# Packing the block and slot numbers of nine run groups into one word

**Profiler page.** The page is one execution under the profiler, slowest core; times in us unless marked ns, Lnnn a source line. Parts: engine busy times, 40 slices in busy tenths (PEclk is TensorE's granted clock), DMA queues, the critical chain, the costliest instruction groups (busy, mean ns, idle before and its releaser), DMA issues.

```text
span 13460.3 us, 190510 instructions
## 1 busy us (share of the span) xinstructions
PE 10049.8 (75%) x68184; PEld 8385.9 (62%) x68289; DVE 7977.4 (59%) x13503; ACT 3712.3 (28%) x6670; POOL 6403.0 (48%) x6626
## 2 busy tenths in 40 slices
PE   6973678677576887655688878877888788898444
PEld 5743567667572333554688778877887788644333
DVE  7674555455367888666677656665666566501334
ACT  2510311303107775332321142114211421154000
POOL 1777757777754775000145504550455045401776
PEclk8876889889798999887899989998999899999555
DMA  1000676666563333225788778877887787775222
GB/s 56 4 3 18 226 228 188 207 182 195 176 178 88 106 106 92 77 75 172 240 291 265 210 249 271 258 210 249 270 259 211 247 273 249 245 300 245 53 53 56
DMA packets 1073025, 2382.12 MB, mean 177 GB/s; under 512 B 199212, under 2 KB 385888, under 8 KB 1045028
## 3 DMA queue, kind: packets, MB, share of 16 engines
q0 software_dynamic: 354208, 926.60, 24.9%
q10 hardware_dynamic: 403392, 811.55, 17.1%
q1 hardware_dynamic: 314564, 632.22, 13.2%
HBM read 1211.29 MB, written 1158.47 MB: 176 GB/s over the span
## 4 chain that ended last, share of the span: by engine, by line
PE 41%; POOL 25%; issue 18%; DVE 8%; DMA 6%; ACT 2%; DVEq 1%; ACTq 0%; POOLq 0%; SPq 0%
PE ps L2058 16%; PE ps L2037 15%; POOL list L742 6%; POOL list_f L742 6%; POOL rows_work L763 6%; POOL rows_work L774 5%; PE ps L2148 5%; POOL rows_work L798 2%; DMA rows_work<-near 2%; DMA rows_work<-messages_R,rows_R 1%; DMA rows_work<-messages_F,rows_R 1%; PE ps L1969 1%; PE ps L2050 1%; DVE rows_work L1512 1%; DVE rows_work L1531 1%
## 5 line engine op out<-in xcount | busy, mean ns | idle before, releaser
L2037 PE MATMUL ps<-H,onehot 128*128 x23760 | 3329.5, 299 | 990.5 <-issue 751.9
L798 POOL DMA_INDIRECT rows_work<-messages_F,rows_R x1890 | 1824.5, 965 | 4271.2 <-DMA messages_F<-rows_work 2582.4
L2037 PEld LDWEIGHTS ps<-H,onehot 128*128 128x128 f32 x23760 | 3143.0, 210 | 1090.9 <-issue 1042.5
L2058 PE MATMUL ps<-rows_work,onehot 128*128 128x128 f32 (+1 forms) x15840 | 2152.0, 286 | 308.7 <-DMA rows_work<-messages_F,rows_R 245.0
L937 ACT CAST onehot<-rows_work 128x512 f32<-128x512 uint8 x1980 | 1222.7, 618 | 4015.4 <-PE ps L2037 2963.6
L2058 PEld LDWEIGHTS ps<-rows_work,onehot 128*128 128x128 f32 x15840 | 2027.6, 199 | 388.1 <-issue 361.1
L1512 DVE TENSOR_TENSOR rows_work<-ps,list_words 128x512 f32<-128x512 f32 x2160 | 1483.2, 688 | 869.2 <-PE ps L2037 865.4
L1520 DVE TENSOR_TENSOR onehot<-ps,list_words 128x512 f32<-128x512 f32 x1980 | 1356.0, 687 | 767.8 <-PE ps L2058 728.6
L763 POOL DMA_INDIRECT rows_work<-rel_table,rows_F x832 | 786.7, 946 | 971.1 <-DMA rel_table<-list_words 717.8
L1969 PE MATMUL ps<-rows_work,onehot 128*128 128x132 f32 (+1 forms) x3520 | 698.5, 361 | 724.1 <-DVE rows_work L1370 526.1
L798 POOL DMA_INDIRECT rows_work<-messages_R,rows_R x1080 | 1021.0, 945 | 386.2 <-issue 253.7
(11 more groups left out here) (350 smaller groups left out, 10850.2 us busy)
## 6 DMA issues: line engine op xcount, KB each, us to landing
messages_F<-rows_work ACTq DMA_DIRECT2D x630, 792.0 KB
messages_R<-rows_work ACTq DMA_DIRECT2D x360, 792.0 KB
rel_table<-list_words SPq DMA_DIRECT2D x196, 1024.0 KB, 3.8
rows_work<-onet SPq DMA_DIRECT2D x480, 192.0 KB
gat_rows<-rows_work SPq DMA_DIRECT2D x220, 264.0 KB, 2.1
rows_work<-gat_rows SPq DMA_DIRECT2D x220, 264.0 KB, 2.7
ADM<-onet SPq DMA_DIRECT2D x240, 192.0 KB
rows_work<-near SPq DMA_DIRECT2D x180, 192.0 KB
```

What stands on the lines that cost most here:

```text
L798: pool.indirect_dma_start(out=ring2[:, G2 % RING2, :], out_offset=None, in_=rows_dram[PASSES[r]], in_offset=bass.IndirectOffsetOnAxis(ap=t ...
L2037: ins = mm(ps[:, G1 % 3, j * P:(j + 1) * P], onet_f[G1 % 2][:, j * P:(j + 1) * P], hflat[:, bass.ds(at["blocks"][g % (NAMED * GPW)], FEAT) ...
L2058: ins = mm(into, member, ring2[:, G2 % RING2, j * AUX:j * AUX + width], start=False, stop=True, skip_group_check=True)
```

**Starting point.**

- median of 3 runs: 13472.21 us (13459.29 to 13474.89)
- span of the profiled execution: 13460.3 us
- TensorE matmul busy: 10049.8 us (75%)
- TensorE weight load busy: 8385.9 us (62%)
- VectorE busy: 7977.4 us (59%)
- ScalarE busy: 3712.3 us (28%)
- GpSimd busy: 6403.0 us (48%)
- chain that ended last: PE 41%, POOL 25%, issue 18%, DVE 8%, DMA 6%
- mean busy share of the 16 DMA engines, slices 20 to 35 of 40: 5 to 8 tenths, mostly 7 and 8
- granted TensorE clock, the same slices: 8 and 9 tenths

**Reference program.**

```python
def _sage_conv(h, src, dst, W_self, W_neigh, b):
    msg_sum = jax.ops.segment_sum(h[src], dst, num_segments=N_NODES)
    deg = jax.ops.segment_sum(jnp.ones_like(dst, dtype=h.dtype), dst, num_segments=N_NODES)
    return h @ W_self + (msg_sum / jnp.maximum(deg, 1.0)[:, None]) @ W_neigh + b
...
def f(y):                      # diffusion: called four times
    return jax.ops.segment_sum(y[src3] * e3, dst3, num_segments=N)
```

**Change tried.** The table has one word for three windows (nine groups) instead of eight words for each window: for each window ten bits, of which six are the block of its first group and two each the distance of its second and third group. TensorE and VectorE load six such words at a time, for 54 groups; before, TensorE loaded 18 block words and 12 slot words for 18 groups, and VectorE 8 words for 24. The block, the slot and the offset are worked out in registers by shifts, masks, additions and a multiplication. In a shared loop the sums use the words that the message side loaded.

```diff
+PACK = 3
-WTAB = 8
+WORDS = WIN // PACK
+FIELD = 10
...
-        def window_words(engine, n, w, words):
-
-            _, values = nc.values_load_multi_w_load_instructions(
-                windows_of[n].rearrange("o (w j) -> o w j", j=WTAB)[:, w:w + min(NAMED, WIN - w), words], engines=(engine,),
-                min_val=0, max_val=(BLOCKS - 1) * FEAT if words.start == 0 else (GPW - 1) * AUX,
-            return values
+        def window_words(engine, n, w, kept):
+
+            if w % (PACK * NAMED) == 0:
+                k = w // PACK
+                _, values = nc.values_load_multi_w_load_instructions(
+                    windows_of[n][:, k:k + min(NAMED, WORDS - k)], engines=(engine,), min_val=0, max_val=(1 << PACK * FIELD) - 1,
+                for word, value in enumerate(values):
+                    kept[k + word] = value
+
+        def window_field(kept, w, at, bits):
+            return (kept[w // PACK] >> (w % PACK * FIELD + at)) & ((1 << bits) - 1)
+
+        def slot_in_window(kept, w, g):
+
+            return window_field(kept, w, 4 + 2 * g, 2).with_bounds(min_val=0, max_val=GPW - 1)
+
+        def first_in_window(kept, w):
+            return window_field(kept, w, 0, 6).with_bounds(min_val=0, max_val=BLOCKS - 1)
+
+        def block_of_group(kept, w, g):
+
+            first = first_in_window(kept, w)
+            return first if g == 0 else (first + slot_in_window(kept, w, g)).with_bounds(min_val=0, max_val=BLOCKS - 1)
...
-                into = acc_flat[:, bass.ds(firsts[w % 8], WSUM)]
+                into = acc_flat[:, bass.ds(first_in_window(kept, w) * AUX, WSUM)]
...
-            def message_group(m, g, at):
+            def message_group(m, g, kept):
-                if g % (NAMED * GPW) == 0:
-                    at["blocks"] = window_words(mybir.EngineType.PE, "FR".index(PASSES[m]), w, slice(0, GPW))
                 if g % GPW == 0:
+                    window_words(mybir.EngineType.PE, "FR".index(PASSES[m]), w, kept)
...
+                of = block_of_group(kept, w, g % GPW) * FEAT
                 for j in range(RUN):
                     ins = mm(ps[:, G1 % 3, j * P:(j + 1) * P], onet_f[G1 % 2][:, j * P:(j + 1) * P],
-                             hflat[:, bass.ds(at["blocks"][g % (NAMED * GPW)], FEAT)], start=True, stop=True)
+                             hflat[:, bass.ds(of, FEAT)], start=True, stop=True)
...
-            def sum_group(r, g, at):
+            def sum_group(r, g, kept, alone):
-                if g % (NAMED * GPW) == 0:
-                    at["slots"] = window_words(mybir.EngineType.PE, n, w, slice(3, 5))
                 if g % GPW == 0:
+                    if alone:
+                        window_words(mybir.EngineType.PE, n, w, kept)
...
+                width = AUX if r in WITH_AUX else FEAT
+                into = bank[:, 0:width] if g % GPW == 0 else bank[:, bass.ds(slot_in_window(kept, w, g % GPW) * AUX, width)]
                 for j in range(RUN):
-                    into = bank[:, 0:width] if g % GPW == 0 else bank[:, bass.ds(at["slots"][w % NAMED * (GPW - 1) + g % GPW - 1], width)]
```

More of the change, by code:

```diff
@@ L105 @@
 CELLS = BLOCKS * BLOCKS
-NAMED = 6
 LOOKED = 4
 GPW = 3
+PACK = 3
+NAMED = 6
 WIN = -(-(((EDGES + (RUN - 1) * CELLS) // RUN) // P + BLOCKS) // GPW)
@@ L113 @@
 L_WORDS = SLOTS1 * REC_W
-WTAB = 8
+WORDS = WIN // PACK
+FIELD = 10
+assert WORDS * PACK == WIN and (BLOCKS - 1) < 64 and PACK * FIELD <= 30
 WSUM = GPW * AUX
@@ L162, in gnn_kernel @@
         slot_dram = dram("slot_f", (2 * TILES,), I32)
-        window_dram = [dram(f"window_{n}", (WIN * WTAB,), I32) for n in (1, 2)]
+        window_dram = [dram(f"window_{n}", (WORDS,), I32) for n in (1, 2)]
         rows_dram = {key: dram(f"messages_{key}", (GROUPS * P, MW)) for key in "FR"}
@@ L186, in gnn_kernel @@
         slot_of = {"F": tables[0:1, :]}
-        windows_of = [tables[32:33, n * WIN * WTAB:(n + 1) * WIN * WTAB] for n in range(2)]
+        windows_of = [tables[32:33, n * WORDS:(n + 1) * WORDS] for n in range(2)]
         block_of = tables[64:65, 0:TILES]
         begins = {"F": tables[96:97, 0:BLOCKS]}
-        assert 2 * WIN * WTAB <= 2 * TILES
         onehot = sb("onehot", [P, UNROLL, P])
@@ L343, in gnn_kernel @@
         cs_bf = [work[:, 14540 + n * 32:14540 + n * 32 + 25].bitcast(BF16)[:, 0:BLOCKS] for n in range(4)]
[L344 to L348, removed]
+        GW9 = PACK * GPW
+        group_no = work[:, 14700:14700 + GW9]
+        group_no_i = hflat[:, 420:420 + GW9].bitcast(I32)
+        group_blk = work[:, 14710:14710 + GW9]
+        group_slot = work[:, 14720:14720 + GW9].rearrange("p (k g) -> p k g", g=GPW)
+        group_cmp = work[:, 5470:5470 + GW9 * BLOCKS].rearrange("p (t b) -> p t b", b=BLOCKS)
+        window_f = work[:, 14730:14730 + PACK]
         window_i = [work[:, 14880 + n * 8:14888 + n * 8].bitcast(I32) for n in range(2)]
@@ L552, in begins_of @@
             return values
-        def window_words(engine, n, w, words):
-            _, values = nc.values_load_multi_w_load_instructions(
-                windows_of[n].rearrange("o (w j) -> o w j", j=WTAB)[:, w:w + min(NAMED, WIN - w), words], engines=(engine,),
-                min_val=0, max_val=(BLOCKS - 1) * FEAT if words.start == 0 else (GPW - 1) * AUX,
-                skip_runtime_bounds_check_because="each is FEAT or AUX times a count of BLOCKS - 1 comparisons, or of the blocks in three groups in a row")
-            return values
+        def window_words(engine, n, w, kept):
[3 more added lines that the diff above has]
+                    windows_of[n][:, k:k + min(NAMED, WORDS - k)], engines=(engine,), min_val=0, max_val=(1 << PACK * FIELD) - 1,
+                    skip_runtime_bounds_check_because="each is three windows' first blocks and slots, of ten bits a window")
+                for word, value in enumerate(values):
[9 more added lines that the diff above has]
+            return first if g == 0 else (first + slot_in_window(kept, w, g)).with_bounds(min_val=0, max_val=BLOCKS - 1)
         def rows_all_written(eng, s):
@@ L609, in _ @@
             for n in range(2):
-                sp.dma_start(window_dram[n].rearrange("(p j) -> p j", j=WTAB), window_i[n][0:WIN, :]).then_inc(windows_written, 16)
+                sp.dma_start(window_dram[n].rearrange("(p j) -> p j", j=1), window_i[n][0:WORDS, PACK:PACK + 1]).then_inc(windows_written, 16)
             sp.wait_ge(windows_written, 32)
@@ L733, in _ @@
             nc.gpsimd.iota(tile_no_i, pattern=[[1, 8]], base=0, channel_multiplier=8).then_inc(iotas, 1)
-            nc.gpsimd.iota(group_no_i, pattern=[[1, GPW]], base=0, channel_multiplier=GPW).then_inc(iotas, 1)
+            nc.gpsimd.iota(group_no_i, pattern=[[1, PACK * GPW]], base=0, channel_multiplier=PACK * GPW).then_inc(iotas, 1)
             nc.gpsimd.iota(own_first, pattern=[[P, GROUPS]], base=0, channel_multiplier=1).then_inc(iotas, 1)
@@ L1154, in _ @@
             st(v.tensor_copy(group_no, group_no_i))
-            st(v.memset(window_i[0], 0), False)
-            st(v.memset(window_i[1], 0))
             for n, first in enumerate((cs[4], cs[13])):
-                st(v.tensor_tensor(group_cmp[:, :, 1:], first[:, 1:].unsqueeze(1).to_broadcast([P, GPW, BLOCKS - 1]),
-                                   group_no.unsqueeze(2).to_broadcast([P, GPW, BLOCKS - 1]), ALU.is_le))
+                st(v.tensor_tensor(group_cmp[:, :, 1:], first[:, 1:].unsqueeze(1).to_broadcast([P, GW9, BLOCKS - 1]),
+                                   group_no.unsqueeze(2).to_broadcast([P, GW9, BLOCKS - 1]), ALU.is_le))
                 st(v.tensor_reduce(group_blk, group_cmp[:, :, 1:], AX, ALU.add))
[L1161 to L1164, removed]
+                blk3 = group_blk.rearrange("p (k g) -> p k g", g=GPW)
+                st(v.tensor_tensor(group_slot, blk3, blk3[:, :, 0:1].to_broadcast([P, PACK, GPW]), ALU.subtract))
+                st(v.scalar_tensor_tensor(out=window_f, in0=group_slot[:, :, 1], scalar=64.0, in1=blk3[:, :, 0], op0=ALU.mult, op1=ALU.add))
+                st(v.scalar_tensor_tensor(out=window_i[n][:, 0:PACK], in0=group_slot[:, :, 2], scalar=256.0, in1=window_f, op0=ALU.mult, op1=ALU.add))
+                for k in range(1, PACK):
+                    st(v.tensor_scalar(window_i[n][:, k:k + 1], window_i[n][:, k:k + 1], FIELD * k, None, ALU.logical_shift_left), k == PACK - 1)
+                st(v.tensor_tensor(window_i[n][:, 0:1], window_i[n][:, 0:1], window_i[n][:, 1:2], ALU.bitwise_or))
+                v.tensor_tensor(window_i[n][:, PACK:PACK + 1], window_i[n][:, 0:1], window_i[n][:, 2:3], ALU.bitwise_or).then_inc(windows_ready, 1)
             TOTAL = cs[6][cells]
@@ L1521, in members_of_group, with add_groups @@
                                 records_of(0 if r < SAGE else n)[:, g, :, 0].unsqueeze(2).to_broadcast([P, RUN, P]), ALU.is_equal).then_inc(members_made, 1)
-            def add_groups(r, w, firsts):
+            def add_groups(r, w, kept):
                 W2 = WIN * r + w
```

(26 more changed lines are left out.)

**Predicted.** TensorE was taken to pace the changed stretches, stopping for word loads. Gross gain 1340 us, less 135 (new loads), 80 (sum passes), 130 (transfers) and 190 (arithmetic), is 805 us: 12670 us, 12400 to 13150 us in 8 of 10 cases.

**After the run.**

| | before | packed |
|---|---|---|
| median | 13465.75 us (13445.77 to 13474.89, 4 runs) | 12759.69 us (12747.41 to 12769.58, 4 runs) |
| span of the profiled execution | 13460.3 us | 12745.5 us |
| chain that ended last | PE 41%, POOL 25%, issue 18% | PE 40%, POOL 30%, issue 15% |

The account below looks back on a forecast made before the run.

Parts of the forecast that it names:

- The stops were 165 of 4.56 us and 165 of 1.58 us: TensorE's idle waits for word loads before message matmuls (4.56 us each) and before the zeroing matmul opening a sum window (1.58 us).
- Six words cost 1.5 us a load: TensorE's new loads: 18 chains of five six-word loads at 1.5 us, priced from 4.36 us for 18 words, cost 135 us.
- The clock gives back 2 us at each of 165 stops: Message matmuls after a stop run slower; without it 2 us a stop return, counted within the 1080 us for message stops.
- The upper bound of 4.3 us a stop: Message matmuls after a stop: at most 30 ns on each of 144 matmul passes could come back.
- Sum passes alone give back half of their stops: Sum-only passes also wait for gathers, so perhaps half of their share comes back: 80 us taken off.
- All seven message passes alone are worth the same: Message stops were counted alike, 165 at 4.56 + 2 us, with no deduction for any of the seven message-only passes.
- Arithmetic: hidden in shared passes, 0.1 us a group in message passes alone: New shifts, masks and additions: hidden in paired passes, 0.1 us on 1890 groups in message-only passes, 190 us taken off.
- The rival of half a microsecond a group: Expressions redone for each of four matmuls: 0.5 us a message group, 1780 us in all, ending about 13900 us; slower 0.07.
- The busy transfers take 130 us: Transfers are 70 to 80% busy in these slices, so a faster pass runs into them: 130 us taken off.

**Why the prediction was right, and where its terms were off.**

The time, 12760 us, lies 90 us above the forecast of 12670 us and inside its range. The main cause is the one named: TensorE stood still while its sequencer loaded block and slot numbers one after the other, and the packed table takes nearly all of that away outside SAGE layers two and three. Before, TensorE was idle for 5.1 us at each of 15 loads in a message pass alone, after it for 1.6 or 2.4 us at each of five. With the old loads and a shift, a mask and a multiplication on each number the kernel took 13594 us, with the new loads and the new arithmetic 12760 us. But several terms missed, and that the sum came within 90 us is partly luck: the terms that were too favourable (clock, sum passes, SAGE) and those that were too dear (arithmetic, transfers) partly cancel.

- *The stops were 165 of 4.56 us and 165 of 1.58 us, 1010 us of idle TensorE, less what the new loads cost.* Right as idle time: after the change the idle time before these two matmul lines is 845 us less. It is not all gain: the idle time before the sum matmuls rose by 277 us.
- *Six words cost 1.5 us a load, 135 us in all, by the price of 18 words.* Mis-sized, since the price is not by the word. With nothing in its way the six-word load took 0.82 and 1.48 us in turn; in a message pass TensorE is idle for 1.6 or 2.4 us at each, in a shared pass for 0 or 0.7 us. What was not foreseen is that the words lie side by side now: with all 30 unpacked words kept, but side by side and each load on a multiple of 16 bytes, the kernel took 12869 us, 583 of the 706 us. So the larger part of what packing brought can be had by the layout (VectorE's loads were laid out so too). In the message passes it is equal (312 us against 311 us), because there the packed kernel pays for its arithmetic (286 us with the arithmetic ahead of the waits); the packed kernel is ahead in the shared passes (499 us against 518 us).
- *The clock gives back 2 us at each of 165 stops, 330 us.* The direction is shown, the size was too large: the granted clock in a message pass alone went from 0.88 to 0.99, and with the unpacked words loaded on 16 bytes, the stops 1.7 us instead of 4.4 us, nine of 13 runs of 144 matmul records took about 17.8 us, where before all took 19.1 to 20.5 us, a difference of 1.6 us between the medians. TensorE's busy time fell by 129 us in the four shared passes and by 41 us in the five message passes alone that became shorter, 170 us for 135 stops. The upper bound of 4.3 us a stop came from 142 ns a matmul record behind a stop and 112 ns in an undisturbed chain, but the 112 ns were those of sum matmuls. In a message pass alone the runs took 123 ns a record at best (17.74 us for 144), which leaves some 2.7 us.
- *Sum passes alone give back half of their stops, some 80 us.* This step failed. They gave back 2 us: GpSimd issues a gather each 1.25 us, 270 times, which is the 338 us of the pass before and after. The stops in those passes had cost nothing, although the profile shows TensorE idle in them.
- *All seven message passes alone are worth the same.* Failed for two of them. In SAGE layers two and three they became 62 us shorter each and the sums after them began no earlier, because GpSimd writes 420 and 411 list columns between two gather passes (544 us for the 420 in both kernels). 124 us of the gain were lost there.
- *Arithmetic: hidden in shared passes, 0.1 us a group in message passes alone, 190 us.* The mechanism and the price per group are shown; the total was mis-sized. With the arithmetic moved ahead of the waits the kernel took 12665 us, 95 us less, 25 us in an unhindered message pass and nothing in a shared one. The 190 us counted the SAGE passes too, where a shorter pass is worth nothing. The rival of half a microsecond a group did not come: the trace has three register instructions a group, not twelve, so the value is worked out once for four matmuls. Its time of about 13900 us also left out what the sum of the forecast takes off; with these terms it would have been about 14260 us.
- *The busy transfers take 130 us.* Not seen where it was expected. In the shared pass the transfers reached a share of 0.97, and TensorE was busy for 494 of 498 us all the same; with the arithmetic ahead a message pass fell to 286 us at a share of 0.92. No run varied the transfers alone, so that a small share stays open.

**What to carry to other kernels.**

In these runs values that an engine loads into registers were paid for by the number of accesses on its sequencer, one after the other, and not by their bytes: first lay the words of one load side by side and let it begin on 16 bytes, then lower their number, and then keep each load short enough to hide behind matmuls already queued. Address arithmetic stood behind the waits of the matmuls that use it until it was forced into a register ahead of them; where a two-buffer chain sets the pace, it is on the critical path. Before an idle stretch of TensorE is counted as gain, look at whether another engine (here GpSimd, at 1.25 us a gather and 1.3 us a list column) already sets the length of the stage, and of the stage behind it.

**What the runs showed of the hardware.**

- A register load of 12 words took 2.87 us when it began 8 bytes past a multiple of 16 and 0.85 us when it began on one, the words side by side in both; 18 words took 4.37 us in threes at a stride of eight words, and 1.59 us side by side on 16 bytes. The Trainium skill, "Runtime: NRT & Kernel Launch", section on instruction fetch mechanics, puts a register load at about 200 ns a register, even in bulk, for loads from HBM. Here the table is in SBUF: the scattered and the unaligned loads agree roughly (0.24 us a word), the aligned ones don't (1.59 us for 18 words, 0.09 us a word).
- A load is not an event for TensorE as long as matmuls are queued: in a shared pass a load of 1.62 us left no gap. The Trainium skill, "Advanced Engine Details and Errata", section on sequencer and instruction queues, says that the sequencer puts engine instructions into a queue and works on control instructions itself; the trace agrees, with 1.1 us of matmuls running on after a load began in a message pass and 2.2 us in a shared one.
- A shift, mask or addition is 36 ns long in the trace but they start 97 ns apart; two of them and a longer fused one behind a wait made a group of 1 us 0.09 us longer where nothing hid them.
